# Macaron transformer layer on 8 cores: score matmuls of the attention that also cover columns left of the causal start

## The chip, the cores and the metric

One Trainium2 chip, all 8 cores, one program launched once on all of them. The time is the device time of the slowest core, in microseconds, as the median over runs. The cores don't talk to each other: cores 0 to 3 (die 0) work on the first sequence, cores 4 to 7 (die 1) on the second.

## What is computed

A layer with half an FFN, attention, and half an FFN, on x of 2 x 4096 tokens x 2048:

```python
x = x + 0.5 * ffn(layernorm(x), U, V, W1, b1, W2, b2)
x = x + attn(layernorm(x), Wq, Wk, Wv, q_to_latent, v_up, Wo)
x = x + 0.5 * ffn(layernorm(x), U, V, W1, b1, W2, b2)

def attn(hs, ...):                       # 16 heads of 128, latent size 64
    q_latent = einsum('bthd,hdl->bthl', Q, q_to_latent)
    logits = einsum('bthl,bsl->bhts', q_latent, latent_k) / sqrt(64)
    logits = where(causal, logits, -1e30)
    band = (abs(i - j) <= 64) & causal
    logits = where(band, logits + 0.5 * logits_recip, logits)
    attn = softmax(logits)
    ctx = einsum('bhts,bshd->bthd', attn, einsum('btl,hld->bthd', latent_v, v_up))
    return ctx @ Wo.T
```

`logits_recip` is a product of the sum of q_latent over the latent axis with the sum of latent_k over it. The FFN mixes 8 experts of rank 64 by a softmax.

## The kernel before

Each core owns 8 of the 32 token tiles of its sequence (128 tokens each, every fourth one), 1024 tokens in all, kept transposed in `x_res` (16 chunks of 128 features x 1024 tokens). A first stage runs LayerNorm, FFN and the latent K and V for all four groups of 1024 tokens, the core's own group last, so that each core has the K and V of the whole sequence (some 1650 us). Then come the Q projection, the attention, the Wo projection and the second FFN of the own tokens.

The attention runs from some 1708 to 3049 us of the span. It loops over 16 heads, and in each over `i` = 0 to 33. Step i below stands for key tile i (0 to 31), of which 128 keys lie on the partitions; the core's 1024 queries lie on the free axis. As four key tiles go with each of the core's own query tiles, key tile i matters for queries from `qlo = 128 * (i // 4)` on. Causality is used in that way: the columns left of `qlo` are skipped. The first `lead = 256` columns from `qlo` on need a mask and the band's extra term, the rest neither.

What one step consists of, with the names that the rows below use:

- **Scores** (`emit_scores`, L1383, PE): `kaug` (65 rows: 64 latent values and one of ones) times `qlat_h`, into the PSUM tile `PC`, which has two banks of 512 columns. The range from `qlo` to 1024 is cut at `qlo + lead` and at the bank limit, one matmul for each piece, pieces outside the lead's banks first. The first matmul in a bank has `start=True` and waits for the exp that last read that bank.
- **Where a step puts its scores** (`pc_delta`): in steps 0 to 15 at their own columns, over both banks. From step 16 on 512 columns or fewer are left. Even steps then shift them to bank 0 and odd ones to bank 1, so that two steps alternate. `dlt` is that shift; it is 0 in steps 0 to 15 and also in steps 17 and 19, where `qlo` is 512 and bank 1 is the place of the columns anyway. From step 20 on it is never 0.
- **Band term** (`emit_outer` L1341, `emit_select` L1401, DVE): `ob`, then `mr` by a predicated copy into one of four buffers.
- **Mask matmul** (`emit_imm`, L1418, PE): identity times `mr`, added to the lead columns of `PC`. It waits for `mr`.
- **Exp** (`emit_exp`, L1440, ACT): `probs` from `PC`, one call a bank. For columns past the lead it waits for the scores, for the lead for the mask matmul.
- **Sums and context** (`emit_sums_ctx`, L1459 and L1462, PE): ones times `probs` into `PB`, and `vexp` times `probs` into `PD`, both accumulated over all steps.

The order on PE is written out by hand. Iteration i issues: a stage that prepares the next head, the mask matmul of step i-1, the sums of step i-2, the scores of step i. The stages for the next head (`emit_A_stage`, iterations 2 to 15 and 26 to 33) start with L1044 in iteration 2, which is used below as the mark of a head. They include the window products L1151 (66 rows), the transpose L1180 in iteration 14 and, behind it, a path over two DMAs (`crow_d`, `bm_row`) and DVE (`cfin` L1216, `crow_bf` L1219). Iterations 22 to 25 hold the closing of the first 512 queries (`sums_sb` on DVE, `rcp_row` on ACT, L1297 on PE); that of the others follows the last step.

```python
                    for i in range(NT + 2):
...
                        if 1 <= i <= NT:
                            emit_imm(i - 1)
                        if i < NT:
                            emit_outer(i)
                        if 1 <= i <= NT:
                            emit_exp(i - 1)
                        if i >= 2:
                            emit_sums_ctx(i - 2)
```

Of the kernel before, what the change touches and what calls it, by code (L numbers as in the profile page):

```python
# [18 lines left out]
NTOK = 1024  # L19
# [99 lines left out]
def qlo_of(s):  # L119
    return 128 * (s // 4)  # L120


def pc_delta(i):
    qlo = qlo_of(i)
    return (512 * (i % 2) - qlo) if NTOK - qlo <= 512 else 0


def split_ranges(lo, hi, cuts):
    pts = sorted({lo, hi} | {c for c in cuts if lo < c < hi})
    return list(zip(pts[:-1], pts[1:]))  # L130
# [503 lines left out]
def build_fused():  # L634
# [31 lines left out]
    with contextlib.ExitStack() as stx:  # L666
# [159 lines left out]
        with contextlib.ExitStack() as attn_stack:  # L826
# [173 lines left out]
            with nc.psum_tensor("PA", [128, NTOK], F32) as PA, \  # L1000
# [322 lines left out]
                for h in range(H):  # L1323
# [25 lines left out]
                    def emit_scores(i, first_waits):  # L1349
                        fw_of[i] = tuple(first_waits)  # L1350
                        qlo = qlo_of(i)
                        lead = min(256, NTOK - qlo)
                        dlt = pc_delta(i)
                        @block.tensor
                        def _(t, i=i, qlo=qlo, lead=lead, ql=ql, dlt=dlt):
                            for sem, val in fw_of[i]:
                                t.wait_ge(sem, val)
                            seen_banks = set()
                            if dlt == 0:
                                pieces = split_ranges(qlo, NTOK,  # L1360
                                                      (qlo + lead, 512))
                            else:
                                pieces = split_ranges(qlo, NTOK,
                                                      (qlo + lead,))
                            lead_banks = {(qlo + dlt) // 512,
                                          (qlo + lead - 1 + dlt) // 512}
                            pieces.sort(key=lambda p: ((p[0] + dlt) // 512
                                                       in lead_banks, p[0]))
                            for (a, b) in pieces:
                                bank = (a + dlt) // 512  # L1370
                                first = bank not in seen_banks
                                if first:
                                    for back in (1, 2):
                                        pe = exp_toks.get(i - back)
                                        if pe is not None and bank in pe:
                                            t.wait_ge(cs.h, pe[bank])
                                            break
                                seen_banks.add(bank)
                                last_in_bank = (b + dlt ==
                                                min(512 * (bank + 1),  # L1380
                                                    NTOK + dlt))
                                stop = last_in_bank and bank not in lead_banks
                                mi = t.matmul(PC[:, a + dlt:b + dlt],  # L1383
                                              kaug[0:65, 128 * i:128 * i + 128],
                                              ql[0:65, a:b],
                                              start=first, stop=stop)
                            mi.then_inc(ct.h, 1)
                        sco_toks[i] = ct.inc()
# [245 lines left out]
```

## Time and profile before

| | us |
|---|---|
| median of 3 runs | 3498.6 (3490.9 to 3563.0) |
| the profiled execution, its own time | 3504.3 |
| its span, slowest core (core 4) | 3502.8 |
| spans of the eight cores | 3462.7 to 3502.8 |
| mean granted clock of the cores | 0.759 to 0.770 |

The profile has one row for each instruction of one execution. A granted clock of 1.00 is TensorE's upper level (2.4 GHz), 0.50 the lower (1.2 GHz); a mean between them says what share of a stretch had which. All rows are of core 4, the slowest, where no other is named. In rows that merge several matmuls (x3), the time runs from the first one's start to the last one's end. The duration of one matmul is longer than the distance to the next, since they overlap in the array.

### The profile page before, as it was taken

Reading aid. Unit: us, or ns where it says so; the run is one execution under the profiler, and the core shown is the slowest. Engines: PE = TensorE matmul, PEld = TensorE weight load, DVE = VectorE, ACT = ScalarE, POOL = GpSimd, SP = SyncE. Lnnn points to the kernel's source line nnn. Section 1 sums busy time; section 2 is a strip of 40 time slices with the busy share of each in tenths; the row PEclk is TensorE's granted clock in tenths of the full one; section 3 lists DMA queues with packets and bytes.
Section 4 is the critical chain, followed back from the end, with each engine's and each line's share of the span. In section 5 each row is a group of like instructions: output and inputs, shape, how many; then the busy total and the mean of one; then the engine's idle time right before and its main releaser. Section 6 shows DMA issues by size and latency. Waiting matters only on the chain.

```text
span 3502.8 us, 31805 instructions; the slowest of 8 cores (3462.7 to 3502.8 us)
## 1 busy us (share of the span) xinstructions
PE 2833.7 (81%) x10719; PEld 1005.3 (29%) x10719; DVE 1118.7 (32%) x2081; ACT 697.7 (20%) x1149; POOL 51.2 (1%) x78
## 2 busy tenths in 40 slices
PE   4988579857985698678388888888888888797996
PEld 1333123312431143233022222222222222242332
DVE  2003220322033202411445555555555544212103
ACT  2111211022102210200033333333333333202110
POOL 0000000000000000000000000000000000000000
PEclk8999789878988798889555555555655555598998
DMA  4420243013310431041000000000000000131322
GB/s 128 72 49 0 99 72 72 1 66 82 72 24 24 123 71 26 0 75 38 16 1 1 1 1 1 1 1 1 1 1 1 1 1 1 22 75 18 77 51 96
DMA packets 14786, 128.16 MB, mean 37 GB/s; under 512 B 6369, under 2 KB 6682, under 8 KB 7562
## 3 DMA queue, kind: packets, MB, share of 16 engines
q0 software_dynamic: 6848, 82.28, 12.7%
q1 hardware_dynamic: 7786, 43.83, 3.5%
q8 instruction: 97, 1.59, 0.2%
q14 instruction: 55, 0.45, 0.0%
HBM read 196.53 MB, written 9.27 MB: 59 GB/s over the span
## 4 chain that ended last, share of the span: by engine, by line
PE 77%; DVE 12%; DMA 4%; issue 3%; ACT 3%; DVEq 0%; POOL 0%; ACTq 0%; SPq 0%; POOLq 0%
PE bp_p L318 23%; PE PD L1462 8%; PE PB L1459 7%; PE PC L1383 6%; DVE xhat L242 5%; PE fe_p L570 4%; PE fe_p L512 4%; PE ln_sum L183 4%; PE ln_sum L186 4%; PE PC L1418 3%; PE PA L1248 2%; PE PA L1297 1%; PE bp_p L331 1%; PE bp_cs L288 1%; DMA x_res<-xall 1%
## 5 line engine op out<-in xcount | busy, mean ns | idle before, releaser
L318 PE MATMUL bp_p<-xhat,wslotP 128*128 128x512 bf16 x2560 | 572.6, 382 | 56.3 <-DVE xhat L242 56.3
L1440 ACT ACTIVATE probs<-PC 128x512 bf16<-128x512 f32 (+3 forms) x768 | 352.4, 487 | 825.8 <-PE PC L1418 462.4
L1462 PE MATMUL PD<-probs,vexp 128*128 128x512 bf16 (+3 forms) x768 | 357.9, 466 | 0.0
L318 PEld LDWEIGHTS bp_p<-xhat,wslotP 128*128 128x128 bf16 x2560 | 245.5, 98 | 381.6 <-issue 101.9
L1459 PE MATMUL PB<-probs,ones_bf 128*1 128x512 bf16 (+3 forms) x768 | 344.6, 449 | 12.4 <-ACT probs L1440 12.3
L1383 PE MATMUL PC<-qlat_h,kaug 65*128 65x256 bf16 (+3 forms) x1088 | 326.3, 399 | 27.7 <-ACT probs L1440 26.9
L176 ACT ACTIVATE ln_sq<-x_res 128x1024 bf16<-128x1024 f32 x144 | 152.1, 1056 | 764.6 <-DVE x_res L580 316.8
L1418 PE MATMUL PC<-mr,ident_bf 128*128 128x256 bf16 (+1 forms) x576 | 187.0, 348 | 80.7 <-DVE mr L1401 78.3
L1401 DVE COPY_PREDICATED mr<-bandm_sb,ob 128x256 bf16<-128x256 uint8 (+1 forms) x512 | 210.7, 411 | 125.9 <-DVE ob L1341 65.3
L358 ACT ACTIVATE bbuf<-bp_p,b_sb 128x1024 bf16<-128x1024 f32 x80 | 89.1, 1113 | 672.1 <-PE bp_p L331 672.1
L183 PE MATMUL ln_sum<-x_res,ones_f 128*1 128x512 f32 x288 | 152.2, 611 | 52.1 <-DMA x_res<-xall 44.2
L1383 PEld LDWEIGHTS PC<-qlat_h,kaug 65*128 65x128 bf16 x1088 | 127.2, 123 | 169.4 <-issue 157.3
L242 DVE TENSOR_TENSOR xhat<-x_res,ln_rrep 128x1024 bf16<-128x1024 f32 x144 | 163.7, 1214 | 24.2 <-PE ln_rrep L232 24.2
L410 DVE TENSOR_SCALAR ffn_zsb<-ffn_z,b_sb 8x1024 f32<-8x1024 f32 x5 | 6.4, 1272 | 471.8 <-PE ffn_z L400 471.8
L186 PE MATMUL ln_sum<-x_res,ones_f 128*1 128x512 f32 x288 | 150.6, 605 | 0.0
L1462 PEld LDWEIGHTS PD<-probs,vexp 128*128 128x128 bf16 x768 | 78.1, 102 | 230.8 <-issue 216.0
L1341 DVE TENSOR_SCALAR ob<-qshrepb,ksumT 128x256 bf16<-128x256 bf16 (+1 forms) x512 | 139.7, 273 | 0.0
L1418 PEld LDWEIGHTS PC<-mr,ident_bf 128*128 128x128 bf16 x576 | 70.7, 125 | 204.8 <-issue 194.8
L318 PE MATMUL bp_p<-bbuf,wslotF 128*128 128x512 bf16 x512 | 113.2, 385 | 18.4 <-DMA wslotF<-woq 18.4
L199 DVE TENSOR_SCALAR ln_m<-ln_sum 1x1024 f32<-1x1024 f32 x9 | 10.9, 1212 | 362.6 <-PE ln_sq L192 362.6
L570 PE MATMUL fe_p<-ffn_vx,wslotP 128*128 128x512 bf16 x512 | 119.7, 399 | 6.6 <-DVE ffn_vx L552 6.6
L1459 PEld LDWEIGHTS PB<-probs,ones_bf 128*1 128x1 bf16 x768 | 60.7, 79 | 208.9 <-issue 191.2
(161 smaller groups left out, 2202.6 us busy)
## 6 DMA issues: line engine op xcount, KB each, us to landing
x_res<-xall SPq DMA_DIRECT2D x16, 2048.0 KB, 8.2
wslotP<-w1q POOLq DMA_DIRECT2D x16, 2048.0 KB, 15.9
wslotP<-varr POOLq DMA_DIRECT2D x4, 2048.0 KB, 15.2
wslotP<-uarr POOLq DMA_DIRECT2D x4, 2048.0 KB, 15.0
wslotP<-wqq POOLq DMA_DIRECT2D x4, 2048.0 KB, 14.8
wslotF<-woq POOLq DMA_DIRECT2D x4, 2048.0 KB, 14.8
wslotF<-w1q POOLq DMA_DIRECT2D x4, 2048.0 KB, 14.9
wslotF<-varr POOLq DMA_DIRECT2D x1, 2048.0 KB, 12.6
```

Source lines behind the costliest of these rows:

```text
L176: s.activation(sq2[par][:, :], src_chunks[c], AF.Square).then_inc(cs.h, 1)
L183: t.matmul(p_sum[:, 0:512], bufs['ones_f'][:, 0:1], src_chunks[c][:, 0:512], start=(c == 0), stop=(c == NCH - 1))
L186: t.matmul(p_sum[:, 512:1024], bufs['ones_f'][:, 0:1], src_chunks[c][:, 512:1024], start=(c == 0), stop=(c == NCH - 1))
L242: v.tensor_mul(dst[:, NTOK * c:NTOK * (c + 1)], src_chunks[c], p_rrep[:, :]).then_inc(cv.h, 1)
L318: mi = t.matmul(P[par][:, 512 * half:512 * half + 512], lhsT, rhs_sb[:, NTOK * k + 512 * half: NTOK * k + 512 * half + 512], start=(k == 0 ...
L570: mi = t.matmul(P[par][:, 512 * half:512 * half + 512], lhsT, vx[:, NTOK * j + 512 * half: NTOK * j + 512 * half + 512], start=(j == 0), s ...
L1383: mi = t.matmul(PC[:, a + dlt:b + dlt], kaug[0:65, 128 * i:128 * i + 128], ql[0:65, a:b], start=first, stop=stop)
L1401: v.copy_predicated(mr_sb[r][:, 0:lead], bandm_sb[:, 256 * r:256 * r + lead], ob_sb[i % 2][:, 0:lead]).then_inc(cv.h, 1)
L1418: mi = t.matmul(PC[:, a + dlt:b + dlt], bufs['ident_bf'][:, :], mr_sb[i % 4][:, a - qlo:b - qlo], start=False, stop=True)
L1440: s.activation(probs[i % 2][:, a:b], PC[:, a + dlt:b + dlt], AF.Exp).then_inc(cs.h, 1)
L1459: t.matmul(PB[:, a:b], bufs['ones_bf'][:, 0:1], probs[i % 2][:, a:b], start=(i == 0), stop=last)
L1462: mi = t.matmul(PD[:, a:b], vex[:, 128 * i:128 * i + 128], probs[i % 2][:, a:b], start=(i == 0), stop=last)
```

## The change

In steps whose shift is 0, the range of the scores now begins at column 0 in place of `qlo`, and `qlo` becomes a further cut. So each of these steps with `qlo` over 0 gets one more matmul of 65 rows, over the columns from 0 to `qlo`: 128 columns in steps 4 to 7, 256 in steps 8 to 11, 384 in steps 12 to 15 and 512 in steps 17 and 19. What it writes is read by nobody. As its bank is then also a bank of this step, the wait for the exp that last read it comes in ahead of it: in steps 17 and 19 that is bank 0, which the exp of step 16 or 18 reads. In steps 4 to 15 the new piece is the first one in its bank and takes over its `start=True` and its wait.

```diff
@@ -1357,8 +1357,8 @@
                             seen_banks = set()
                             if dlt == 0:
-                                pieces = split_ranges(qlo, NTOK,
-                                                      (qlo + lead, 512))
+                                pieces = split_ranges(0, NTOK,
+                                                      (qlo, qlo + lead, 512))
                             else:
                                 pieces = split_ranges(qlo, NTOK,
                                                       (qlo + lead,))
```

On PE, in a step from 12 to 15 of the first head, the scores stand like this before:

```order
L1354 UNCONDITIONAL_BRANCH
L1383 MATMUL PC<-qlat_h,kaug 128x128 x2
L1383 MATMUL PC<-qlat_h,kaug 128x384
L1143 UNCONDITIONAL_BRANCH
L1151 MATMUL PA<-kwin_sb,qlat_h 128x256
```

and now:

```order
L1354 UNCONDITIONAL_BRANCH
L1383 MATMUL PC<-qlat_h,kaug 128x384
L1383 MATMUL PC<-qlat_h,kaug 128x128 x2
L1383 MATMUL PC<-qlat_h,kaug 128x384
L1143 UNCONDITIONAL_BRANCH
L1151 MATMUL PA<-kwin_sb,qlat_h 128x256
```

A matmul of 384 columns has come in ahead of the others. On PE around steps 17 and 18 of that head, before, from the scores of step 17 on:

```order
L1383 MATMUL PC<-qlat_h,kaug 128x256 x2
L1412 UNCONDITIONAL_BRANCH
L1418 MATMUL PC<-mr,ident_bf 128x256
L1448 UNCONDITIONAL_BRANCH
L1459 MATMUL PB<-probs,ones_bf 1x512
L1462 MATMUL PD<-probs,vexp 128x512
L1354 UNCONDITIONAL_BRANCH
L1383 MATMUL PC<-qlat_h,kaug 128x256 x2
```

and now:

```order
L1383 MATMUL PC<-qlat_h,kaug 128x512
L1383 MATMUL PC<-qlat_h,kaug 128x256 x2
L1412 UNCONDITIONAL_BRANCH
L1418 MATMUL PC<-mr,ident_bf 128x256
L1448 UNCONDITIONAL_BRANCH
L1459 MATMUL PB<-probs,ones_bf 1x512
L1462 MATMUL PD<-probs,vexp 128x512
L1354 UNCONDITIONAL_BRANCH
L1383 MATMUL PC<-qlat_h,kaug 128x256 x2
```

The 512 columns are added in step 17 alone; step 18 is as it was, and step 19 reads like step 17. No instruction is moved or taken out, on PE or on another engine.

## Rows read from the trace of the kernel before

**Rows 1.** The page's head and its busy time by engine.
```profile
span 3502.8 us, 31805 instructions; the slowest of 8 cores (3462.7 to 3502.8 us)
PE 2833.7 (81%) x10719; PEld 1005.3 (29%) x10719; DVE 1118.7 (32%) x2081; ACT 697.7 (20%) x1149; POOL 51.2 (1%) x78
```
**Rows 2.** The page's 40 slices, in tenths.
```profile
PE   4988579857985698678388888888888888797996
PEclk8999789878988798889555555555655555598998
```
**Rows 3.** Stretches from L1044 on: length, busy PE PEld DVE ACT POOL, PEclk.
```profile
1743.10:2897.20 1154.10, 1005.73 (x3543) 328.88 (x3542) 588.01 (x1414) 371.45 (x756) 13.22 (x14) 0.58 0.00 1
1909.90:1991.70 81.80, 71.18 (x254) 23.41 (x253) 42.00 (x101) 26.52 (x54) 0.94 (x1) 0.58 0.00 1
1743.10:1827.60 84.50, 75.02 (x254) 23.72 (x253) 41.99 (x101) 26.52 (x54) 0.94 (x1) 0.54 0.00 1
2811.90:2897.20 85.30, 75.22 (x254) 23.71 (x253) 41.94 (x101) 26.52 (x54) 0.94 (x1) 0.54 0.00 1
```
**Rows 4.** Stretches of the head from 1991.7 us on and the next head's begin.
```profile
2002.40:2033.90 31.50, 31.50 (x99) 10.09 (x98) 15.33 (x39) 9.80 (x22) 0.00 (x0) 0.50 0.00 1
2036.00:2042.80 6.80, 6.80 (x23) 2.16 (x24) 3.59 (x12) 2.39 (x5) 0.00 (x0) 0.51 0.01 2
2042.80:2049.60 6.80, 5.29 (x26) 2.07 (x26) 1.92 (x5) 3.26 (x7) 0.00 (x0) 0.99 0.01 2
2049.60:2076.90 27.30, 21.86 (x86) 7.54 (x86) 16.40 (x36) 6.77 (x15) 0.94 (x1) 0.50 0.00 0
2076.90:2083.70 6.80, 5.25 (x22) 1.46 (x19) 2.94 (x7) 4.31 (x6) 0.00 (x0) 1.00 0.01 2
```
**Rows 5.** The same stretches, PE of L1383 alone (three), then of L1151 (one).
```profile
2002.40:2033.90 31.50, 9.11 (x30) 0.50 0.00 1
2036.00:2042.80 6.80, 1.90 (x6) 0.51 0.01 2
2073.40:2076.90 3.50, 0.28 (x2) 0.51 0.00 0
2002.40:2033.90 31.50, 3.37 (x8) 0.50 0.00 1
```
**Rows 6.** Stretches of core 2 (the head from 2729.0) and of core 1 (from 2733.1).
```profile
2729.00:2814.00 85.00, 73.84 (x255) 23.98 (x255) 41.97 (x101) 26.53 (x54) 0.94 (x1) 0.56 0.00 1
2732.00:2738.80 6.80, 5.25 (x22) 1.54 (x20) 3.38 (x8) 4.02 (x6) 0.00 (x0) 1.00 0.00 0
2783.20:2786.60 3.40, 2.12 (x13) 0.78 (x10) 1.92 (x5) 2.04 (x5) 0.00 (x0) 1.00 0.00 0
2733.10:2821.30 88.20, 77.64 (x255) 24.26 (x254) 41.98 (x101) 26.54 (x54) 0.94 (x1) 0.52 0.00 1
2790.60:2794.00 3.40, 2.02 (x12) 0.78 (x10) 1.93 (x5) 2.13 (x5) 0.00 (x0) 1.00 0.00 0
```
**Rows 7.** Timeline: the scores of step 6 (896 columns).
```profile
2008.74 0.95 PE L1383 MATMUL PC<-qlat_h,kaug 65*128 65x512 bf16 x3
```
**Rows 8.** Timeline of steps 17 to 20 on ACT and PE.
```profile
2038.57 0.60 ACT L1440 ACTIVATE probs<-PC 128x512 bf16<-128x512 f32 x1 [1.34 <-PE PC L1418]
2039.74 0.63 PE L1383 MATMUL PC<-qlat_h,kaug 65*128 65x256 bf16 x2
2042.37 0.60 ACT L1440 ACTIVATE probs<-PC 128x512 bf16<-128x512 f32 x1 [1.10 <-PE PC L1418]
2042.95 0.38 PE L1383 MATMUL PC<-qlat_h,kaug 65*128 65x256 bf16 x2
2043.38 0.38 PE L1459 MATMUL PB<-probs,ones_bf 128*1 128x512 bf16 x1
2045.19 0.32 PE L1459 MATMUL PB<-probs,ones_bf 128*1 128x384 bf16 x1
```
**Rows 9.** The wait of step 15's mask matmul, in the timeline.
```profile
2036.00 0.37 PE L1418 MATMUL PC<-mr,ident_bf 128*128 128x128 bf16 x2 [1.90 <-DVE mr L1401]
```

## Prediction

> **What bounds the kernel now.** I read the page's first lines, then its forty slices, then the attention in stretches, one head at a time, and at last single rows. TensorE works 81% of the span, no other engine over 32% [rows 1]. The slices show two kernels in one: outside slices 20 to 35 PEclk is 7 to 9 tenths, inside, in the attention that the change touches, it is 5 or 6 with PE at 8 [rows 2]. From L1044 of one head to L1044 of a later one, 14 heads, core 4 needs 1154.1 us, so 82.44 us a head, with PE busy 1005.7 of them and a mean clock of 0.58 [rows 3]. DVE is busy half of that time and ACT a third. So a head is bound by PE, and PE by a clock that stands mostly at its lower level (0.50, 1.2 GHz).
>
> Inside the head that starts at 1991.7 us the clock has two short stretches at 1.00 (2.4 GHz): the late one from 2042.8 to 2049.6, in steps 19 to 23, and the early one of the next head from 2076.9 to 2083.7, in its steps 2 to 4. All else runs at 0.50, also the 31.5 us of steps 5 to 15, in which PE has no gap at all [rows 4]. Being busy does not raise it there. What PE did before it rose: between 2036.0 and 2042.8 the matmuls with 65 rows (L1383; L1151 with 66 isn't there) take 1.90 of 6.8 us, 28%. In the 31.5 us in which it did not rise, L1383 and L1151 take 9.11 and 3.37 us, 40% [rows 5]. Before the early rise they take 0.28 of 3.5 us, 8%. So far as these rows go, the clock rises after work with 128 rows, and 65-row matmuls dilute it.
>
> What the stretches are worth can be read from heads that lack one. With both, a head takes 81.8 us; without the early one 84.5 and 85.3 [rows 3]. Core 2 has a head of 85.0 us whose early stretch is there (2732.0 to 2738.8) and whose late one comes at 54.2 us into the head instead of 51.1 and lasts 3.4 us instead of 6.8. Core 1 has a head of 88.2 us with no early stretch and a short late one, 57.5 us in [rows 6]. I take 2.8 us for the early stretch (81.8 to 84.5, between 2.7 and 3.5) and 3.0 for the late one (85.0 less 81.8 is 3.2, 88.2 less 85.3 is 2.9).
>
> **The change, part by part.** It adds matmuls at L1383 and nothing else: 128 columns in steps 4 to 7, 256 in steps 8 to 11, 384 in steps 12 to 15, 512 in steps 17 and 19. That is 14 matmuls and 512 + 1024 + 1536 + 1024 = 4096 columns a head. The results are never read, so no other engine has more to do.
>
> *Price of a column.* At 0.50 the scores of step 6 (896 columns) take 0.95 us and those of step 17 (512) 0.63: 0.32 us for 384 columns, 0.83 ns each [rows 7, 8]. At 1.00, 512 columns take 0.38 us and 384 take 0.32, 0.47 ns each [rows 8]. A column of 65 rows costs what one of 128 rows costs. All 4096 at 0.50 come to 3.41 us a head.
>
> *Where it is on the path.* In steps 5 to 15 PE has no idle time and ACT waits for it, so added time is head time, with one exception; the scores of step 4 open that time. Between the transpose (L1180, step 14) and the matmul L1418 of step 15 the path runs over two DMAs and DVE, and PE waits 1.90 us at 2036.00 for DVE's mr [rows 9]. The scores of steps 14 and 15 lie in that time: 2 x 384 x 0.83 ns = 0.64 us are hidden, and 1.26 us of wait remain. That leaves 3.41 - 0.64 = 2.77 us in 15 heads; the last head prepares no next one, has no such wait and pays 3.41.
>
> *The wait it adds.* In steps 17 and 19 the new piece writes bank 0, which the step before used, so PE now waits for the exp of step 16 or 18 before its scores. Queued behind are the mask matmul of that step and the next sums, and ACT waits for them. ACT's exp of step 16 ends at 2039.17, 0.57 us before PE comes to the scores at 2039.74: nothing at the low clock. Step 18's ends at 2042.97 and PE comes at 2042.95 [rows 8]. I take 0.1 us a head here and keep 0 and 0.6 (one whole exp) as bounds.
>
> *What the columns do to the clock.* The 1024 columns of steps 17 and 19 fall into the work ahead of the late rise. With 0.85 us more of 65-row work, the share there goes from 28% to (1.90 + 0.85) of 7.65 us, 36%, near the 40% at which the clock stayed low for 31.5 us. Also, all of it comes 0.43 + 0.85 + 1.28 - 0.64 = 1.9 us later in the head than now. From below, the stretch stays (0 us); from above it is gone in every head (3.0 us). I take nine in ten heads, 2.7 us, since by its share the diluted work is nearer to the stretch that never rose. The steps 20 and 21 have nothing added, so the clock may rise after them; but then it covers steps 22 and on, where PE waits for DVE and ACT. That is the head of 85.0 us, which gained nothing by it.
>
> The early rise has no added work before it. But it is delicate: in the heads shown it comes 3.0 us (core 2) and 3.5 us (core 4) after L1044 or not at all, and on core 4 the first and the last of the 14 heads lack it. Once heads take another time than 81.8 us I expect it to be hit by chance. From below it stays (0 us), from above it is gone (2.8); I take 0.7 of the heads, 2.0 us.
>
> *Sum.* A head: 81.8 + 2.77 + 0.1 + 2.7 + 2.0 = 89.4 us, against 82.44 now: 6.9 more. 15 heads make 104 us, the last one 3.4 (its own stretches left out): 107 us. The profiled execution took 3504.3 us (span 3502.8), so it would take 3611; it lies 5.7 us over the median of 3498.6, which gives 3606 for a median. I put down 3605, 3.0% slower.
>
> The Trainium skill, in "TensorE: Matmul & The Clock Gate", section "Part 1: The HAM clock gate", says that the slow clock is the default and that activity releases it, and the page advises to keep TensorE continuously busy. By that rule more matmuls could only help, and the time would come out as in the third rival below. This case's trace disagrees for its steps 5 to 15: 31.50 of 31.5 us busy at a clock of 0.50.
>
> **The rivals.** First, both stretches stay where they are. For it: the late rise also came in heads that lack the early one, so some shift is borne. Then only columns are paid: 15 x 2.87 + 3.4 = 46 us, 3545, 1.3% slower. It decides whether the verdict falls within 2%, about what a measurement of this kernel can tell from no change. Against it: the dilution, and the 85.0 and 88.2 us heads, which show how easily a stretch slips.
>
> Second, only the late stretch goes and the early one stays as often as now: 82.44 + 2.87 + 3.0 = 88.3, so 15 x 5.87 + 3.4 = 91 us, 3590. For it: no added work stands before the early rise. Against it: it must find the same place in heads of another length.
>
> Third, the other side, faster: more matmuls keep the clock up. The place would be steps 5 to 15, which follow the early stretch, and where PE alone sets the pace. A further stretch of 6.8 us at 1.00 gives back about 3.0 us. One in each head makes up for the columns; three give 15 x (2.87 - 9.0) = -92 us, so 3407. It decides from the point where a head holds two and a half more of them: only there is it over 2% faster. Against it: those steps are already without a gap, what is added is of the diluting kind, and it takes the share of 65-row work up, not down.
>
> Fourth, the wait in steps 17 and 19 becomes the bound: two exps exposed, 2 x 0.6 x 15 = 18 us on top of the forecast, 3623. Against it: 0.57 us of room in the first of the two. That the change does nothing can't be: no instruction is taken out, and the order shows the added ones on PE.
>
> **How the numbers follow.** Forecast 0.60 (with the fourth rival's 18 us at its upper side 0.65), first rival 0.22, second 0.10, third 0.03. Slower by over 2% (over 3569 us) are forecast, second and fourth: 0.75. Within 2% is the first, 0.22. Faster is the third, 0.03. The range begins a little below the first rival, at 3538, and ends at 3640: with no stretch at all, a head is 88.2 + 2.87 = 91.1, 15 x 8.6 + 3.4 = 133 us, 3632, and a little of the wait.
>
> **What would show it.** L1383 has 224 more rows (1088 now), PE's busy time 90 to 150 us more (71.2 us a head with both stretches, 77.6 in the 88.2 us head) with other lines' means higher, since more of them run at 0.50; DVE and ACT keep their busy times. PEclk of the attention falls from 0.58 to 0.52 to 0.54, heads last 88 to 91 us, and the wait of L1418 for mr at step 15 is 0.6 us shorter. If heads stand at 85 us and the clock at 0.57 or more, the step on the clock is wrong and the first rival holds. If a head shows 1.00 in steps 5 to 15, the third does.

## The result, and the profile after

| | before | the change |
|---|---|---|
| median of all runs of the comparison, us | 3498.4 (10 runs) | 3588.8 (9 runs) |
| median of those that the ratio is taken from | 3495.6 (7 runs) | 3585.2 (6 runs) |
| ratio, 95% interval | 1 | 1.0256 (1.0238 to 1.0274) |
| span of the slowest core in the profiled execution | 3502.8 | 3595.2 |
| spans of the eight cores | 3462.7 to 3502.8 | 3536.6 to 3595.2 |
| mean granted clock of the cores | 0.759 to 0.770 | 0.736 to 0.759 |

In some executions of most kernels here the cores of one die show a lower granted clock and take longer: the first row includes them, the ratios and the times of the experiments leave them out, and as the profiled execution of one kernel below (the additions with 128 rows) is of that kind, its rows are of core 2, on the other die.

The change makes the kernel 2.6% slower. The forecast was 3605 us with a range of 3538 to 3640, slower by over 2% at 0.75.

The page's head, its busy times and its slices, after:

```profile
span 3595.2 us, 32285 instructions; the slowest of 8 cores (3536.6 to 3595.2 us)
PE 2955.4 (82%) x10943; PEld 1046.7 (29%) x10943; DVE 1118.8 (31%) x2081; ACT 697.8 (19%) x1149; POOL 51.4 (1%) x78
PE   5998579857985798494798999898989889988896
PEclk8999789978997899697555555555555555589898
```

Against [rows 1, 2], PE has 224 more matmuls and 121.7 us more busy time, DVE and ACT have what they had, and slices 20 to 35, the attention, all stand at 5 in PEclk, where one stood at 6 before. The group of the scores among the costliest, with its idle time behind the second bar:

```profile
L1383 PE MATMUL PC<-qlat_h,kaug 65*128 65x256 bf16 (+3 forms) x1312 | 399.3, 425 | 22.9 <-ACT probs L1440 22.2
```

It was x1088 and 326.3 us with 27.7 us of idle time. So 73 of the 122 us are the score matmuls themselves; the rest is other lines that now run more often at the low clock. PE waits less in front of the scores, not more. (In these groups the first number is the busy time, the second the mean ns of one matmul.)

Stretches of core 4, the slowest (length, busy PE PEld DVE ACT POOL, PEclk): 14 heads from L1044 on, one head without any time at 1.00, the next head, and the two stretches at 1.00 inside it.

```profile
1741.70:2985.90 1244.20, 1117.92 (x3739) 365.86 (x3738) 588.02 (x1414) 371.50 (x756) 13.22 (x14) 0.53 0.00 1
2186.30:2276.80 90.50, 82.35 (x269) 26.42 (x268) 42.00 (x101) 26.64 (x54) 0.94 (x1) 0.50 0.00 1
2276.80:2363.80 87.00, 77.39 (x269) 25.87 (x269) 41.99 (x101) 26.53 (x54) 0.94 (x1) 0.56 0.00 1
2280.40:2287.20 6.80, 5.21 (x21) 1.46 (x19) 2.89 (x6) 4.31 (x6) 0.00 (x0) 1.00 0.00 0
2335.00:2338.40 3.40, 2.12 (x11) 0.97 (x11) 1.65 (x5) 2.00 (x4) 0.00 (x0) 1.00 0.00 0
```

The first row answers to the first of [rows 3]: 88.87 us a head in place of 82.44, 6.43 x 14 = 90 us, against 92.4 us by which the span grew. The rest of the attention, from the last of these marks to the last L1297, grew by 9.7 us (from 151.6 to 161.3), and what lies ahead of the first mark and behind the attention was 7.4 us shorter, though the change doesn't touch it. Most of that (6.0 us) lies behind: 453.9 us before and 447.9 now on core 4, while the other seven cores have 446 to 451 in both kernels. The heads of core 4 alternate: one of about 87.0 us has the early stretch and a late one that comes 58.2 us in and lasts 3.4 us, the next of about 90.4 us has neither. Other cores do better. Core 5, a head with both stretches and its late one:

```profile
1992.90:2078.20 85.30, 74.99 (x269) 25.53 (x269) 41.99 (x101) 26.54 (x54) 0.94 (x1) 0.58 0.00 1
2047.70:2054.50 6.80, 5.29 (x27) 2.03 (x25) 2.10 (x6) 3.09 (x6) 0.00 (x0) 1.00 0.00 0
```

That is 85.3 against 81.8 us for a head with both before: 3.5 us with the clock stretches kept. I sorted the 14 heads of all 8 cores, 112, by where the granted clock is 1.00 ("late" is a stretch of 6.8 us that begins 50 to 57 us into the head):

| heads | before | mean us | after | mean us |
|---|---|---|---|---|
| early and late | 88 | 82.1 | 35 | 85.2 |
| early, and 3.4 us late | 4 | 85.0 | 34 | 87.3 |
| early only | 0 | | 6 | 88.6 |
| late only | 19 | 84.7 | 4 | 87.4 |
| neither, or 3.4 us near the end | 1 | 88.2 | 33 | 90.4 |
| all | 112 | 82.7 | 112 | 87.65 |

So of the 5.0 us that the mean head lost, some 3 are the head with both stretches getting longer, and the rest is stretches lost; on the slowest core, which sets the time, the clock has about half.

### The profile page after: what moved, and what is told of

Its sections match the earlier page's. It is cut to its first block, busy times and chain, and to the rows that moved or that the text cites. A ratio compares the mean times of both kernels' runs of the same rounds, so it can differ in the third digit from the quotient of the medians.

```text
span 3595.2 us, 32285 instructions; the slowest of 8 cores (3536.6 to 3595.2 us)
## 1 busy us (share of the span) xinstructions
PE 2955.4 (82%) x10943; PEld 1046.7 (29%) x10943; DVE 1118.8 (31%) x2081; ACT 697.8 (19%) x1149; POOL 51.4 (1%) x78
## 4 chain that ended last, share of the span: by engine, by line
PE 78%; DVE 11%; DMA 4%; issue 3%; ACT 3%; DVEq 0%; POOL 0%; ACTq 0%; SPq 0%; POOLq 0%
PE bp_p L318 22%; PE PD L1462 8%; PE PB L1459 7%; PE PC L1383 7%; DVE xhat L242 5%; PE fe_p L570 4%; PE fe_p L512 4%; PE ln_sum L183 4%; PE ln_sum L186 4%; PE PC L1418 3%; PE PA L1297 2%; PE PA L1248 2%; PE bp_p L331 1%; PE bp_cs L288 1%; DMA x_res<-xall 1%
## 5 line engine op out<-in xcount | busy, mean ns | idle before, releaser
L1383 PE MATMUL PC<-qlat_h,kaug 65*128 65x256 bf16 (+3 forms) x1312 | 399.3, 425 | 22.9 <-ACT probs L1440 22.2
L1462 PE MATMUL PD<-probs,vexp 128*128 128x512 bf16 (+3 forms) x768 | 375.7, 489 | 0.0
L1459 PE MATMUL PB<-probs,ones_bf 128*1 128x512 bf16 (+3 forms) x768 | 358.7, 467 | 11.5 <-ACT probs L1440 11.3
L1418 PE MATMUL PC<-mr,ident_bf 128*128 128x256 bf16 (+1 forms) x576 | 196.0, 363 | 62.1 <-DVE mr L1401 59.4
L1383 PEld LDWEIGHTS PC<-qlat_h,kaug 65*128 65x128 bf16 x1312 | 162.6, 131 | 214.3 <-issue 210.4
L1418 PEld LDWEIGHTS PC<-mr,ident_bf 128*128 128x128 bf16 x576 | 73.7, 130 | 202.7 <-issue 190.2
## 6 DMA issues: line engine op xcount, KB each, us to landing
wslotF<-w1q POOLq DMA_DIRECT2D x4, 2048.0 KB, 13.7
```

The lines of the kernel that those rows point to most:

```text
L1383: mi = t.matmul(PC[:, a + dlt:b + dlt], kaug[0:65, 128 * i:128 * i + 128], ql[0:65, a:b], start=first, stop=stop)
L1418: mi = t.matmul(PC[:, a + dlt:b + dlt], bufs['ident_bf'][:, :], mr_sb[i % 4][:, a - qlo:b - qlo], start=False, stop=True)
L1459: t.matmul(PB[:, a:b], bufs['ones_bf'][:, 0:1], probs[i % 2][:, a:b], start=(i == 0), stop=last)
L1462: mi = t.matmul(PD[:, a:b], vex[:, 128 * i:128 * i + 128], probs[i % 2][:, a:b], start=(i == 0), stop=last)
```

## The experiments

Each kernel was timed in 3 rounds, the last two in 5, beside runs of the kernel before on the same chip; ratios are to those.

**Which part of the columns costs.** The change made in steps 4 to 15 alone:

```diff
-                                pieces = split_ranges(qlo, NTOK,
-                                                      (qlo + lead, 512))
+                                pieces = split_ranges(0 if i < 16 else qlo, NTOK,
+                                                      (qlo, qlo + lead, 512))
```

> The columns are added in steps 4 to 15 alone (3072 a head), none in steps 17 and 19. Dilution theory (65-row work just ahead of the late rise makes it slip): the late stretch at 1.00 stays in nearly every head, so only columns are paid, 1.92 us a head (2.56 less the 0.64 hidden behind the DMA path), and the early stretch is lost by chance in up to half of the heads (2.8 us each): 3498 + 31 to 52 = 3529 to 3550, PEclk of the attention 0.55 to 0.58. Rival, any added column makes the stretches slip: late stretches at 57 us or later in most heads, 3570 or more.

and in steps 17 and 19 alone (the same line with `qlo if i < 16 else 0`):

> The columns are added in steps 17 and 19 alone (1024 a head). Dilution theory: the late stretch comes later than 53 us into the head or is short or gone in most heads, so a quarter of the columns gives well over half of the loss: 0.85 for the columns and up to 3.0 for the clock, 3498 + 14 + 30 to 45 = 3540 to 3557. Rival, only the count of columns matters: a quarter of the 90 us, 3520; columns alone without any clock loss: 3512.

Measured: steps 4 to 15 give 3529 to 3533 us, ratio 1.009 (1.006 to 1.012), as expected; steps 17 and 19 give 3556 to 3581 us, ratio 1.018 (1.016 to 1.021), more than expected. So 3072 of the added columns cost some 31 us and the 1024 others some 64 us, together 95, near the 90 of the whole. A head of each, core 7 of both:

```profile
2081.70:2166.00 84.30, 73.94 (x266) 25.17 (x265) 41.99 (x101) 26.56 (x54) 0.94 (x1) 0.58 0.00 1
```

```profile
1832.20:1921.00 88.80, 79.75 (x257) 24.77 (x256) 42.07 (x101) 26.55 (x54) 0.94 (x1) 0.50 0.00 1
```

With steps 4 to 15 alone, 111 of 112 heads keep a late stretch of 6.8 us (in two of them it begins behind 57 us). With a third of these columns, but in steps 17 and 19, only 10 heads do, and 52 have no stretch at all (88.6 us in the mean). A quarter of the work carries two thirds of the loss, by where it stands: in front of the late rise.

**Is it that the matmuls have 65 rows?** The same columns in the same places, but the added matmul is `ident_bf` times `vexp`, with 128 rows (it is as little read as the other):

```diff
+                                if a < qlo:
+                                    t.matmul(PC[:, a:b], bufs['ident_bf'][:, :],
+                                             vex[:, a:b],
+                                             start=first, stop=stop)
+                                    continue
                                 mi = t.matmul(PC[:, a + dlt:b + dlt],
```

> The same added columns in the same places into the same banks, but from 128-row operands (the identity and the head's vexp) in place of the 65-row ones. Dilution theory: the late stretch comes back in nearly every head, at 55 us or earlier and 6.8 us long, heads of 85 us and below, 3525 to 3550. Rival, the clock follows how busy PE is, or the length of the head, and not the rows: like the changed kernel, 3589 within 10 us, with late stretches at 58 us or none in most heads of the slowest core.

Measured: 3516 to 3521 us, ratio 1.0059 (1.0037 to 1.0082). It is faster than expected. A head of core 2, and a stretch inside it:

```profile
2001.50:2082.60 81.10, 68.48 (x268) 23.75 (x267) 41.94 (x101) 26.63 (x54) 0.94 (x1) 0.67 0.00 1
2029.30:2043.00 13.70, 10.53 (x62) 4.58 (x60) 8.79 (x22) 5.02 (x12) 0.00 (x0) 1.00 0.00 1
```

A stretch at 1.00 has come in at 27.8 us into the head, 13.7 us long, where the kernel before has 0.50 without a gap in PE. Equal in number of columns and in place, the additions cost 0.6% with 128 rows and 2.6% with 65. The moving data of these matmuls (`vexp`) are real numbers, the weights an identity.

If that is so, the scores of the kernel before hold its own clock down. This can be turned round: the kernel before, with `kaug` and `qlat_h` of 128 partitions, zeros in the unused ones (row 65 of `kaug` is zeroed after its last other use), and the scores taken over all 128 rows. The sum is the same and so is the number of columns.

```diff
-        kaug = e(nc.sbuf_tensor("kaug", [66, 4096], BF16))
+        kaug = e(nc.sbuf_tensor("kaug", [128, 4096], BF16))
...
+            v.memset(kaug[64:128, :], 0.0).then_inc(cv.h, 1)
...
-            qlat_b = [ea(nc.sbuf_tensor(f"qlat_h{i}", [66, NTOK], BF16))
+            qlat_b = [ea(nc.sbuf_tensor(f"qlat_h{i}", [128, NTOK], BF16))
...
+                    v.memset(qlat_b[q][64:128, :], 0.0).then_inc(cv.h, 1)
...
-                                              kaug[0:65, 128 * i:128 * i + 128],
-                                              ql[0:65, a:b],
+                                              kaug[:, 128 * i:128 * i + 128],
+                                              ql[:, a:b],
```

> The kernel before with no column added, but its score matmuls take 128 rows: kaug and qlat_h have zeros in rows 66 to 127, and row 65 of kaug is zeroed after its last other use. Rows theory: PE gets to the upper clock in steps 5 to 15 too, PEclk of the attention 0.75 or more, steps 5 to 15 bound by exp and DVE (about 2 us in place of 2.2 to 3.1), some 8 to 11 us less a head, 3498 - 120 to -170 = 3330 to 3380. Rival, what counts is switching data and not rows, so zeros do nothing: 3498 within 15 us and PEclk 0.57 to 0.58 as before.

Measured: 3372 to 3373 us, ratio 0.964 (0.961 to 0.967), 3.6% faster than the kernel before. All on core 5, its slowest: the slices' clock, a head and its long stretch, and what stands at the end of that stretch:

```profile
PEclk8999789887999789979857777777776777798998
```

```profile
2118.10:2194.00 75.90, 62.06 (x255) 21.45 (x254) 41.74 (x101) 27.00 (x54) 0.94 (x1) 0.72 0.00 1
2135.40:2155.80 20.40, 15.96 (x83) 6.41 (x81) 13.12 (x35) 8.18 (x18) 0.00 (x0) 1.00 0.01 2
```

```profile
2156.26 0.37 PE L1435 MATMUL PC<-mr,ident_bf 128*128 128x128 bf16 x2 [3.52 <-DVE mr L1418]
```

The steps that stood at 0.50 for 31.5 us [rows 4] now run for 20.4 us at 1.00, until step 15, whose mask matmul waits 3.52 us for `mr` (L1435 is L1418 of before). PE's busy time for the same work is 2657.1 us in place of 2833.7. The mean head of all cores is 75.1 us, before 82.7.

The changed kernel with the same zeros under its scores:

> The changed kernel with its score matmuls, the added ones too, on 128 rows (zeros below), to be set against the padded kernel before (e5_padded_scores, 3372). Theory: no clock loss is left to pay, only columns at 0.47 ns where the clock is up, partly beside waits for DVE: 1.0 to 1.9 us a head, 3388 to 3402. Rival, added columns cost the 90 us that they cost in the change whatever their rows: 3460.

Measured: 3402 to 3403 us, ratio 0.974 (0.972 to 0.976). The 4096 columns cost 30 us on top of the padded kernel, at the upper end of what was expected, and 90 on top of the plain one; here a head is 1.63 us longer (76.72 against 75.09), for columns of which many run at 1.00. And with zeros also under the other matmuls of few rows, `vt_sb`, `vup_sb` and `kwin_sb` (L1248, 64 rows, and L1151, 66), on the padded kernel before:

```diff
-        vt_sb = e(nc.sbuf_tensor("vt_sb", [64, 4096], BF16))
+        vt_sb = e(nc.sbuf_tensor("vt_sb", [128, 4096], BF16))
...
-            kwin_sb = ea(nc.sbuf_tensor("kwin_sb", [66, 16 * 128], BF16))
+            kwin_sb = ea(nc.sbuf_tensor("kwin_sb", [128, 16 * 128], BF16))
...
-            vup_sb = ea(nc.sbuf_tensor("vup_sb", [64, H * 128], BF16))
+            vup_sb = ea(nc.sbuf_tensor("vup_sb", [128, H * 128], BF16))
```

> No column added; the padded kernel before, with zeros also below the 64 rows of vt_sb and vup_sb (L1248 of the kernel before) and the 66 of kwin_sb (L1151). Rows theory: the upper clock comes also in steps 24 to 31, whose 1.6 us fall to the 1.4 of DVE, and earlier in step 5, so 1.5 to 4 us less a head than with padded scores alone: 3310 to 3350, PEclk of the attention over 0.80. Rival, those steps have too many gaps for it: 3372 within 10 us.

Measured: 3349 to 3359 us, median 3354.0, ratio 0.9605 (0.958 to 0.963). It is the fastest of all kernels here, 4.0% under the kernel before, though the median lies 4 us over the expected range. Against the kernel with padded scores alone the intervals of the ratios overlap a little; the mean head of all cores is 73.5 us against 75.1. A head on core 4 and a stretch that has come in late in it:

```profile
2024.90:2099.00 74.10, 59.16 (x255) 21.43 (x254) 41.51 (x101) 26.85 (x54) 0.94 (x1) 0.78 0.00 1
2083.60:2090.40 6.80, 4.50 (x41) 2.65 (x40) 5.71 (x15) 1.49 (x5) 0.94 (x1) 0.99 0.01 2
```

The new stretch (58.7 us in) covers steps in which PE is busy only 4.50 of 6.8 us, so it brings little; what is late next is DVE with `mr`. The row of the waits (us in all, times, longest) between 1750 and 2900 us, on core 7, its slowest:

```profile
PE PC L1443 <- DVE mr L1426: 142.9, 198, 3.6
```

The mask matmul waits 142.9 us in this kernel. In the change the same group had 59.4 us of idle time for `mr` (core 4, the whole span).

**The wait in steps 17 and 19.** The added piece of these steps written to bank 1, their own, so that no exp of the step before is waited for; and in steps 4 to 11 the added piece moved ahead of the others (the edit is against the kernel before):

```diff
+                            if dlt == 0:
+                                pieces = [(0, qlo)] * (qlo > 0) + pieces
                             for (a, b) in pieces:
+                                extra = a < qlo
+                                if extra:
+                                    sh = 512 if i >= 16 else 0
+                                    bank = (a + sh) // 512
...
+                                    t.matmul(PC[:, a + sh:b + sh],
```

> The same added columns as in the change (65 rows, same lengths and steps), but in steps 17 and 19 they go into bank 1, ahead of the real scores there, so that PE has no new wait for the exp of step 16 or 18. Theory (columns plus clock, the wait costs 0.1 us a head or less): like the changed kernel, 3589 within 12 us. Rival, the wait is part of the loss: 0.6 to 1.2 us a head less, 3570 to 3580, with L1383's idle time for probs lower than in the changed kernel.

Measured: 3555 to 3558 us, ratio 1.0183 (1.0163 to 1.0203), where the change has 1.0256: some 26 to 30 us faster. The expectation, that it stays where the change is, missed. My account lacked something, since the trace gives the wait no time: at the low clock, from the scores of step 17 to those of step 18 is 2.12 us in both kernels (1.69 before, and 512 x 0.83 ns = 0.43 more). The change shows it on core 4, steps 17 to 19, without an idle time in front of any row:

```profile
2239.17 1.06 PE L1383 MATMUL PC<-qlat_h,kaug 65*128 65x512 bf16 x3
2240.02 0.42 PE L1418 MATMUL PC<-mr,ident_bf 128*128 128x256 bf16 x1
2240.37 0.58 PE L1459 MATMUL PB<-probs,ones_bf 128*1 128x512 bf16 x1
2240.89 0.61 PE L1462 MATMUL PD<-probs,vexp 128*128 128x512 bf16 x1
2241.29 0.64 PE L1383 MATMUL PC<-qlat_h,kaug 65*128 65x256 bf16 x2
...
2242.98 1.06 PE L1383 MATMUL PC<-qlat_h,kaug 65*128 65x512 bf16 x3
```

What differed was that 77 of 112 heads had both stretches in place of 35, and that the head came 0.43 us later to step 15 (its mask matmul stands 46.98 us into the heads with an early stretch, median, against 46.55 in the change). So the two edits were told apart, and the second was replaced by a plain delay. First the change with bank 1 alone:

```diff
+                                if a < qlo and i >= 16:
+                                    bank = 1
...
+                                if a < qlo and i >= 16:
+                                    t.matmul(PC[:, a + 512:b + 512],
```

> The changed kernel with one thing different: in steps 17 and 19 the added 512 columns go into bank 1, so the wait for the exp of step 16 or 18 is gone; steps 4 to 15 keep their order to the letter (in e4_no_new_wait they did not). Theory: the wait costs nothing directly, since from the scores of step 17 to those of step 18 it is 2.12 us in the changed kernel and in e4 alike where the clock is low: 3589 within 10 us. Rival, the wait is what e4_no_new_wait won by: 3556 within 8 us.

then the change with the 384 added columns of step 12 computed twice, and with those of steps 12 and 13:

```diff
+                                if a < qlo and i in (12,):
+                                    t.matmul(PC[:, a + dlt:b + dlt],
+                                             kaug[0:65, 128 * i:128 * i + 128],
+                                             ql[0:65, a:b],
+                                             start=first, stop=True)
```

> The changed kernel with still more work: the 384 added columns of step 12 are issued twice, 0.32 us more a head. Landing theory (the late stretch comes at 54 to 55 us or slips to 58 according to where the head stands against the clock's rises, and a head 0.3 us longer stands better): late stretches at 54 to 55 us in most heads, as in e4_no_new_wait, whose heads were 0.3 us longer before step 12: 3550 to 3570, faster than the change with less work. Rival, more work costs more: 3589 + 5 = 3594.

> As e9_one_more_384, and the same once more in step 13: 0.64 us more a head than the change. Landing theory: the head overshoots the good place, the late stretch comes too soon after the added work of step 17 in part of the heads and is gone there, heads of 85.6 where it holds and 89 where not: 3575 to 3610, slower than e9_one_more_384 by more than its 5 us of work. Rival, more work costs more: 3599; or the gain grows with length: 3560 or less.

Measured: bank 1 alone 3588 and 3600 us, with heads like the change's (both stretches in 30, neither in 30, mean 87.87 us against 87.65). So taking the wait away gains nothing; the second time lies a little over what was expected. One piece more: 3544 and 3546 us, some 40 us less than the change, with more work in it, and less than expected. Two pieces more: 3575 to 3577 us, ratio 1.021 (1.014 to 1.028), at the lower end of what was expected.

That more work makes it faster is a claim that two runs don't carry, so this kernel was timed again, beside one that has the same 384 columns elsewhere (`i in (5, 6, 7)`, where the added piece has 128 columns):

> The kernel of the run with 384 more columns in step 12, timed again in more rounds, since its earlier figure rests on two undisturbed runs. If the place at which the heads' stretches at 1.00 land decides, it is again 3535 to 3550 us (ratio to before 1.011 to 1.015) and most heads last 85.3 us. If the earlier figure was chance, it is the change plus 0.32 us a head, 3590 to 3600 (1.027 or more).

> The changed kernel with the 128 added columns of steps 5, 6 and 7 computed twice: also 384 more columns of 65 rows a head, but nine steps earlier and in three matmuls. If what counts is how late the head reaches steps 19 to 23, it behaves as with the 384 columns in step 12: 3535 to 3555 us, most heads 85.3 us with both stretches. If what counts is what stands at step 12, it is the change plus its price, 3590 to 3600 us.

Measured: again one piece more in step 12, median 3552.1, ratio 1.0143 (1.0120 to 1.0167); three small pieces in steps 5 to 7, median 3550.4, ratio 1.0159 (1.0116 to 1.0201). Both intervals lie wholly under the change's (1.0238 to 1.0274). The second landed inside what was expected, the repeat inside it by its ratio and 2 us above it by its median. A head of the first (core 4), and one of the second (core 2):

```profile
2194.30:2279.70 85.40, 75.30 (x270) 25.70 (x269) 41.99 (x101) 26.64 (x54) 0.94 (x1) 0.58 0.00 1
```

```profile
2170.60:2256.00 85.40, 75.26 (x271) 25.81 (x270) 42.00 (x101) 26.65 (x54) 0.94 (x1) 0.58 0.00 1
```

**Where a late stretch lands.** In every head of these kernels with both stretches (6.8 us each) the late one begins 51.2 us after the begin of the early one (in the kernel before it is 47.8 in 87 heads). I call that time of a head its moment, also in heads where the clock then stays low, and looked at which instruction stands there. Three heads: one of the change that misses it (core 4, early stretch from 2280.40, moment 2331.6), one that takes it (core 5, 2047.7), and one of the kernel with one piece more, timed again (core 4, 2249.2; L1388 is L1383 of before). First the scores of step 19 in the timeline, of the change on core 4, then on core 5, then of the other kernel.

```profile
2330.71 1.06 PE L1383 MATMUL PC<-qlat_h,kaug 65*128 65x512 bf16 x3
```

```profile
2047.13 0.89 PE L1383 MATMUL PC<-qlat_h,kaug 65*128 65x512 bf16 x3
```

```profile
2248.72 0.85 PE L1388 MATMUL PC<-qlat_h,kaug 65*128 65x512 bf16 x3
```

And the busy time of the score matmuls in the 3.4 us ahead of the moment, in the same order.

```profile
2328.20:2331.60 3.40, 1.53 (x5) 0.62 (x5) 0.50 0.01 2
```

```profile
2044.30:2047.70 3.40, 1.28 (x5) 0.61 (x5) 0.50 0.00 0
```

```profile
2245.80:2249.20 3.40, 1.28 (x5) 0.53 (x5) 0.50 0.00 0
```

Step 19's scores begin 0.9, 0.6 and 0.5 us ahead of the moment. In the head that misses, most of them lie in front of it, 1.53 us of 65-row work against 1.28 in the two that take it. The same reading over all heads with an early stretch, by the exact times of the records:

| kernel | step 15 at (median, us into the head) | late stretch kept | missed, step 19 begins 0.60 us or more ahead | missed, step 19 begins less than 0.07 us ahead or after |
|---|---|---|---|---|
| the change | 46.55 | 35 | 34 | 6 |
| bank 1 alone | 46.49 | 30 | 33 | 4 |
| one piece more | 46.85 | 96 | 0 | 12 |
| the same again | 46.84 | 89 | 0 | 14 |
| three small ones | 46.85 | 89 | 0 | 12 |
| no new wait | 46.98 | 77 | 0 | 28 |
| two pieces more | 47.17 | 34 | 0 | 70 |

In all 450 heads that keep the stretch, step 19's scores begin between 0.06 and 0.59 us ahead of the moment; in none of the 213 that miss it do they begin between 0.07 and 0.59. So it is not the amount of added work in a head that decides whether the late rise comes, but where its steps stand to the moment. The change comes to step 19 just too early; 0.32 us of further work puts most heads right, and 0.64 us pushes most of them past.

Two kernels don't fit these positions. With the columns in steps 4 to 15 alone all 62 heads with an early stretch keep the late one, wherever step 19 stands. With those of steps 17 and 19 alone, where the head has come further at the moment, 5 of 32 keep it, and step 19 begins 2.19 to 2.25 us ahead there. What the positions stand for shows when the score matmuls are counted in the 3.4 us ahead of the moment, as above, in every head of all nine traces: they are busy 1.27 or 1.28 us in each of the 517 heads that keep the stretch. Of the 240 that miss it, 185 have more, up to 1.70 us, and the other 55 have 1.28 too but stand within 0.1 us of a place where it becomes more. In the kernels of the table the reason lies in the order of the steps: step 17's scores begin 3.81 us ahead of step 19's and last 1.06 us. When step 19 comes earlier, more of its own group lies ahead of the moment; when it comes later, the end of step 17's group does. A head of the kernel with two pieces more (core 4, the head from 1733.7), where step 19 begins 0.28 us behind the moment of 1788.0 and the stretch is missed:

```profile
1784.60:1788.00 3.40, 1.61 (x5) 0.50 0.02 5
```

This is a reading of traces, not an experiment: no run changed the rows of steps 17 and 19 alone and held the rest.

## Why the prediction was right

The time lies inside the range and the mechanism is the forecast's: the columns are paid, the late stretch is mostly lost, the early one in part. That the mean head of core 4 came within 0.5 us of it is partly luck, since two terms were off in opposite directions.

**The columns.** That they are paid is shown. Step 15's mask matmul stands 46.55 us into a head with an early stretch, before 44.48: 2.07 us where 0.43 + 0.85 + 1.28 - 0.64 = 1.92 was counted. The 0.64 us hidden are there to the hundredth: 1.26 us of the wait for `mr` remain, as worked out from [rows 9].

```profile
2323.16 0.37 PE L1418 MATMUL PC<-mr,ident_bf 128*128 128x128 bf16 x2 [1.26 <-DVE mr L1401]
```

Of the sum's 2.77 us a head, heads with both stretches show 3.1 (82.1 to 85.2) to 3.5 (81.8 to 85.3): the term was 0.3 to 0.7 us too small. In the change the late stretch also begins 3.4 us further behind the early one than before (51.2 against 47.8); what part of the excess that makes was not measured. The padded pair gives 1.63 us for the same columns, where much of the head is at 1.00.

**The wait.** Taken at 0.1 us with 0 and 0.6 as bounds: the kernel without it is no faster. That kills the fourth rival.

**The late stretch.** Counted at 3.0 us in nine heads of ten. The price was near (a head with the early stretch only is 88.6, with both 85.2, which is 3.4; with a short one 58 us in it is 87.3). The share was too high in the mean: it is missed or cut short in 73 of 112 heads, and on core 4 in all 14. The reason given, that 65-row work ahead of the rise dilutes it, is borne out by three runs: the split of the change, the additions with 128 rows, the padded scores. But the prediction's comparison of 28% with 40% could not say how many heads. It took the 6.8 us ahead of the rise [rows 5], and that work is not spread evenly over them: in the second half of that stretch the scores already take 1.27 of 3.4 us in the kernel before.

```profile
2039.40:2042.80 3.40, 1.27 (x4) 0.51 0.00 0
```

The change's heads that keep the stretch have 1.28 us there, hardly more. Which heads lose it depends on where steps 17 and 19 stand to the moment, and that was not in the working.

**The early stretch.** Counted as lost in 0.7 of the heads, "hit by chance". It is missing in 37 of 112 heads (before in 20), and on core 4 in 7 of 14. Whether it comes goes with the length of the head before: after a head with both stretches (84.7 to 85.8 us) it comes in 32 of 32, after one with a short late stretch (87.0 to 88.3 us) it fails in 29 of 29, and after the rest it comes in 38 of 43. Its price was too high too where the late one is gone: 90.5 against 88.6 is 1.9 us, not 2.8.

**The sum.** A head of core 4 is 88.87 us where 89.4 was forecast. With both stretches it was counted at 81.8 + 2.87 = 84.7 and takes 85.3, 0.6 us more; the clock was counted at 2.7 + 2.0 = 4.7 us and took 88.87 - 85.3 = 3.6, 1.1 us less. The span was to grow by 107 us and grew by 92.4. Of the 15 us between, 7 are the 14 heads, under 1 the end of the attention, and 7.4 the parts outside of it, which the forecast rightly left out and which differ from one execution to the next. The remaining 2 us to the median of 3588.8 come from the profiled execution, which took 3596.8 us and so lies 8 us over it, where the forecast took 5.7.

One reading in the working was wrong: the top of the range took the head of 88.2 us for one "with no stretch at all", but it has a short late one [rows 6]. So the 91.1 us stood for a head that still had a part of the clock; heads with neither are 90.5 us.

**The rivals.** The first (both stretches stay, 3545 us) describes 35 of 112 heads, and it is what the kernel with one piece more does as a whole, at 3550. The second (3590, only the late one goes) is nearer to 3588.8 than the forecast is, but its mechanism isn't what happened: the early one goes too, in part, and the late one in part stays. The third is refuted as far as this kernel goes: no head of the change shows 1.00 in steps 5 to 15. The padded kernel shows what stood in the way: with the same matmuls and columns, these steps get the high clock when their scores use 128 rows. The Trainium skill, in "TensorE: Matmul & The Clock Gate", section "Part 1: The HAM clock gate", has activity release the slow clock. The traces don't agree where activity means busy time: the change has 0.50 in a head with 82.35 of 90.50 us busy, the padded kernel 1.00 in a stretch with 15.96 of 20.4 us busy.

**Still open.** The positions were moved by experiments, but that the 65-row work ahead of the moment is what counts there was read from traces: no run puts the 1024 columns elsewhere with the head's timing held. Why the moment lies where it does was not tested either. Whether zeros count in full like other numbers was not measured either; the added matmuls of 128 rows and the padded scores both turned the clock up.

## What to carry to other kernels

Where TensorE is without a gap and its granted clock is still low, look at how many rows its matmuls contract over: filling the unused partitions with zeros added no TensorE instruction here and gave 3.6 to 4.0%. Where the clock comes in short stretches, read a change head by head and sort the heads by their stretches; the mean over the span hides that one moment in the loop decides. And price a small change of work by more than one variant: here 0.32 us more of it in a head was worth -1.1%, and a verdict on the work alone would have been wrong either way.

## What the runs showed of the hardware

- More work made the kernel faster: 384 useless columns a head on top of the change took it from some 3585 to some 3551 us (ratios to before 1.0256 and 1.0143 or 1.0159).
- Zeros in partitions 65 to 127 raised the granted clock of the attention's slices from 5 tenths (6 in one) to 7 in 13 of 15, at the same number of matmuls, and took the kernel to 0.964 of its time.
- The same columns, added in the same steps, cost 0.6% over 128 rows and 2.6% over 65.
- The late stretch begins 51.20 us after the early one in all 517 heads with both, in nine traces of eight kernels with different work between them (all with added columns of 65 rows; in the kernel before it is 47.79 in 87 heads of 88); with heads of 85.3 us the pattern repeats from head to head, and in the change it falls into pairs of 87.0 and 90.4 us.
